# Rebuilding the routing stage of a two-block attention and expert kernel, with its bias, reciprocals and zero rows moved into the attentions

## The chip, the cores and the metric

The kernel runs on one core of a Trainium2 chip. The metric is the device time of one execution in microseconds; a profile of one execution shows the engines: PE (TensorE matmul), PEld (TensorE weight load), DVE (VectorE), ACT (ScalarE), POOL (GpSimd) and SP (SyncE, which issues the DMAs).

## The reference, cut to what matters

Eight sequences of 1024 tokens, 256 features, 16 heads of width 16, 32 experts. Four stages follow one another, each added to the running `x`:

```python
x = x + attn_a(layernorm(x))     # 4 key/value groups, relative positions
x = x + ffn(layernorm(x))        # top-1 of 32 experts, capacity 320
x = x + attn_b(layernorm(x))     # 16 full heads, with biases
x = x + ffn(layernorm(x))

# inside attn_a                              # inside ffn
scores = q @ k + q @ E[dist]                 logits = xt @ w_router
out = softmax(scores) @ v                    top1, gate = argmax, max of softmax(logits)
return out @ Wo.T                            pos = rank of the token within its expert
                                             slot = top1 * 320 + pos  (if pos < 320)
                                             y = (silu(buf @ wg) * (buf @ wu)) @ wd
                                             return xt + gate * y[slot]
```

The argument of `ffn` is the normalized row, and it is also added to the result.

## The kernel before, in words

The program is a row of stages with a barrier between them: `project` A, `attend` A, `after_attention` A (the routing stage), `experts` A, `project` B, `attend` B, `after_attention` B, `experts` B, `combine`. Tile names begin with the stage: `Aa_`, `Ba_` for the attentions, `Ao_`, `Bo_` for the routing stages.

**attend** works through 64 units (a sequence, a group of four heads and one half of the queries, 512 columns) of 8 windows (128 keys each): 512 windows. In a window PE makes four score tiles `pE` (128 keys by 512 queries, one for each head, L679 in A and L671 in B, from 50 rows of `qs` and `ks`: three parts of 16 and two rows that hold the negated maximum), ACT exponentiates each into `probs` (L849), and PE multiplies the four `probs` of the window before with the values into `pO` (`weigh`, L751). Thirteen windows ahead PE also makes the tiles `pM` (L726, L714; 48 rows), from which DVE takes the maxima (L787, L790). Scores stand in rows 0 to 63 for even heads and 64 to 127 for odd ones; a score matmul and a maximum matmul on the other half stand side by side in the program. `pE` is a ring of 4 PSUM banks, `pM` one of 3. A unit ends with `copy_out` (L870), by which ACT copies `pO` to `osb`; the first `weigh` of the next unit waits for it, since there is one `pO`. SP then stores the four heads and, apart, the row of sums (`store_out`, L642). Attention A also makes relative rows `rel` (L738, L857), and adds near blocks by transposes (L694).

Every engine has its own program, written by `windows`, which walks an index `k` and lets each step run for window `k + ahead`. The order of an engine's work is thus set by the list of (ahead, every, step) that it gets. Of ACT's list: `[(0, 1, exp(0)), (-WIN - 1, WIN, copy_out), (0, 1, exp(1)), ...]`, with WIN = 8: the copy of a unit stands behind the first exponential of the second window of the next unit.

**after_attention** works through 16 chunks of 512 tokens. It first loads all sums, inverts them on DVE (L983) and stores them for a broadcast load. Then for each chunk: SP loads `osl` and the reciprocals `den`; DVE multiplies them (`divide`, L1031); PE projects (`project_out`, L1137); DVE adds the residual (`add`, L1040), takes mean and variance, waits for ACT's square root (L1117) and normalizes into `xn` (L158, in `normalize_steps`); POOL adds `xn` to `X` (`add_normalized`, L1064); PE turns `xn` (L1146), ACT copies it (L1122), PE makes the logits (`route`, L1155); DVE chooses the expert (`choose`, L1004 to L1013); PE counts (L1164 to L1169); DVE ranks (`rank`, L1021 to L1026); POOL makes the slot numbers (`place`, L1082 to L1090) and sends the rows off with four indirect DMAs (`scatter`, L1095). In B, POOL also adds the output bias to `X` (L1068). `chunk_loop` sets the order on each engine by (lag, step), with a hardware loop on all engines but POOL. DVE's order is divide of chunk c+2, add and normalize of c, choose of c-1, rank of c-2.

Of the kernel before, what the change touches and what calls it, by code (L numbers as in the profile page):

```python
# [16 lines left out]
F32 = mybir.dt.float32  # L17
# [414 lines left out]
K2M = K2 + 2  # L432
# [7 lines left out]
RING = 4  # L440
MAXRING = 3
# [68 lines left out]
def attend(nc, kind, Q, K, V, OV, DN, emb, RR, MD, identF):  # L510
# [8 lines left out]
    names = "pe_full pe_free max_full max_free nm_ready ms_hi ms_ready md_out probs_used ot_copied"  # L519
# [4 lines left out]
    NV = 1 if A else HG  # L524
    at_ring = ring_places(A)
    with ExitStack() as ctx:
# [10 lines left out]
        osb = sb("osb", [P, 2, HALF])  # L537
        nm = sb("nm", [P, 2, HG * 4])
        ms = sb("ms", [P, 2, HG * 4], F32R)
        mT = sb("mT", [2 * HG * 4, P], F32R)  # L540
        mpart = sb("mpart", [P, 2, HG * 4, 3 if A else 2])
        if A:
            rel = sb("rel", [P, NREL2], F32R)
# [8 lines left out]
        with nc.Block() as block:  # L552
            @block.vector
            def _(dve):
                nc.vector.memset(ks[32:64, :, :, :].bitcast(F32), 1.0)
                nc.vector.memset(ks[96:128, :, :, :].bitcast(F32), 1.0)
# [16 lines left out]
        def reduced(u, h, qb):  # L573

            return 4 * (WIN * u + 4 * (h // 2) + qb) + 4 - 2 * (h % 2)

        with nc.Block() as block:
            @block.sync
            def _(sp):
# [53 lines left out]
                def load_max(g):  # L633
# [3 lines left out]
                    for p in range(2):  # L637
                        row = 64 * p + K2
# [16 lines left out]
                for k in range(2):
                    sp.wait_ge(s["od_out"][k], 16 * (HG + 1) * UNITS // 2)

            @block.tensor
            def _(pe):
# [40 lines left out]
                def maximum(odd, half):  # L700
                    def step(g):
                        u, w, (_, _, qh) = place(g)
                        h, qb, row = 2 * (w // 4) + odd, w % 4, 64 * odd
                        at = reduced(u, h, qb) - 2 + half
                        out = pM[:, at % MAXRING, :]
# [4 lines left out]
                        wait(pe, s["max_free"], at - MAXRING + 1)  # L710
                        query = qs[row:row + K2, u % BODY, h // 2, qb * P:(qb + 1) * P]
                        keys = ks[row:row + K2, (u // 2) % 3]
# [15 lines left out]
                        last.then_inc(s["max_full"], 1)  # L728
# [44 lines left out]
            def _(dve):  # L773
                def maximum(g):
# [6 lines left out]
                    for odd in (1, 0):  # L781
                        h = 2 * (w // 4) + odd
                        at = h * 4 + qb
                        first, second = (pM[:, (reduced(u, h, qb) - 2 + half) % MAXRING, :] for half in range(2))

# [3 lines left out]
                        if not A:  # L789
                            nc.vector.reduce_max(mpart[:, u % 2, at, 1:2], second, AX.X).then_inc(s["max_free"], 1)  # L790
                            continue
# [9 lines left out]
                    if w % 4 == 3:  # L801
                        dve.wait_ge(s["max_free"], 4 * (g + 1))
                        of = slice(2 * (w - 3), 2 * (w + 1))
                        nc.vector.reduce_max(nm[:, u % 2, of], mpart[:, u % 2, of, :], AX.X,
                                             negate=True).then_inc(s["nm_ready"], 1)
                    if w == WIN - 1:
                        dve.wait_ge(s["nm_ready"], 2 * (u + 1))
# [7 lines left out]
                windows([(LEAD_MAX, 1, maximum)])  # L815
# [22 lines left out]

# [599 lines left out]
```

## Time and profile before

| | us |
|---|---|
| runs of the kernel before: median (lowest to highest of 3) | 5261.52 (5242.74 to 5307.24) |
| the profiled execution: its time, its span | 5238.72, 5236.7 |
| attention A, window 310 to 2282 of the span | 1972 |
| routing A, 2304 to 2555 | 251 |
| attention B, 3143 to 4572 | 1429 |
| routing B, 4603 to 4866 | 263 |

Over the span PE is busy 86%, DVE 69%, ACT 52%, POOL 29%. These are averages over stages with different limits, so each stage is read by itself. A row of the timeline is: start (us), duration (us), engine, line, operation, output and inputs, count, and in brackets the idle time of that engine just before it and what ended it. A count above 1 means that like instructions were merged into one row.

### The profile page before, as it was taken

Reading aid. Unit: us, or ns where it says so; the run is one execution under the profiler, and the core shown is the slowest. Engines: PE = TensorE matmul, PEld = TensorE weight load, DVE = VectorE, ACT = ScalarE, POOL = GpSimd, SP = SyncE. Lnnn points to the kernel's source line nnn. Section 1 sums busy time; section 2 is a strip of 40 time slices with the busy share of each in tenths; the row PEclk is TensorE's granted clock in tenths of the full one; section 3 lists DMA queues with packets and bytes.
Section 4 is the critical chain, followed back from the end, with each engine's and each line's share of the span. In section 5 each row is a group of like instructions: output and inputs, shape, how many; then the busy total and the mean of one; then the engine's idle time right before and its main releaser. Section 6 shows DMA issues by size and latency. Waiting matters only on the chain. (4 is left out here: it accounts for less than half of the span.)

```text
span 5236.7 us, 80162 instructions
## 1 busy us (share of the span) xinstructions
PE 4495.4 (86%) x26090; PEld 2392.0 (46%) x26090; DVE 3615.4 (69%) x8541; ACT 2743.5 (52%) x5260; POOL 1498.7 (29%) x1726
## 2 busy tenths in 40 slices
PE   7589999999999999956697869999999999855792
PEld 4345555555555555535465533333333333344561
DVE  5477776777776776738323868999999999678122
ACT  2257776676676776630111217777777777701110
POOL 3344444444444444406301830000000000057004
PEclk8779998999998998977798979999999999976896
DMA  6687887888777787634353752222222222132455
GB/s 204 193 262 241 244 243 224 245 242 243 230 242 226 236 252 236 209 85 157 116 177 117 274 185 49 56 52 56 56 55 57 57 57 57 27 122 71 154 178 156
DMA packets 580291, 830.34 MB, mean 159 GB/s; under 512 B 65399, under 2 KB 464751, under 8 KB 579928
## 3 DMA queue, kind: packets, MB, share of 16 engines
q1 hardware_dynamic: 567640, 793.03, 50.8%
q0 software_dynamic: 12288, 32.80, 2.0%
q8 instruction: 187, 3.06, 0.2%
q14 instruction: 176, 1.44, 0.1%
HBM read 466.57 MB, written 359.68 MB: 158 GB/s over the span
## 5 line engine op out<-in xcount | busy, mean ns | idle before, releaser
L849 ACT ACTIVATE Aa_probs<-Aa_pE 128x512 f32<-128x512 f32 x2048 | 1127.6, 602 | 601.0 <-PE Aa_pE L694 481.8
L849 ACT ACTIVATE Ba_probs<-Ba_pE 128x512 f32<-128x512 f32 x2048 | 1065.2, 605 | 284.6 <-PE Ba_pE L671 284.0
L787 DVE TENSOR_REDUCE Aa_mpart<-Aa_pM 128x1 f32<-128x512 f32 x1024 | 705.6, 689 | 538.3 <-PE Aa_pM L726 529.4
L726 PE MATMUL Aa_pM<-Aa_ks,Aa_qs 48*128 48x512 f32 (+3 forms) x2688 | 871.5, 415 | 6.3 <-DMA Aa_ks<-ka_parts 2.6
L714 PE MATMUL Ba_pM<-Ba_ks,Ba_qs 48*128 48x512 f32 x2048 | 761.0, 455 | 111.5 <-DMA Ba_ks<-kb_parts 34.0
L787 DVE TENSOR_REDUCE Ba_mpart<-Ba_pM 128x1 f32<-128x512 f32 x1024 | 701.8, 685 | 124.5 <-PE Ba_pM L714 121.7
L790 DVE TENSOR_REDUCE Ba_mpart<-Ba_pM 128x1 f32<-128x512 f32 x1024 | 696.7, 680 | 0.0
L679 PE MATMUL Aa_pE<-Aa_qs,Aa_ks 50*128 50x512 f32 (+3 forms) x2048 | 678.2, 397 | 2.9 <-DMA Aa_qs<-maxima 2.9
L751 PE MATMUL Aa_pO<-Aa_probs,Aa_vals 128*32 128x512 f32 x4096 | 586.7, 646 | 75.4 <-ACT Aa_osb L870 42.7
L671 PE MATMUL Ba_pE<-Ba_qs,Ba_ks 50*128 50x512 f32 x2048 | 613.6, 420 | 0.0
L679 PEld LDWEIGHTS Aa_pE<-Aa_qs,Aa_ks 50*128 50x128 f32 x2048 | 357.5, 197 | 539.5 <-ACT Aa_probs L849 470.7
L751 PE MATMUL Ba_pO<-Ba_probs,Ba_vals 128*32 128x512 f32 x4096 | 548.1, 607 | 1.1 <-ACT Ba_osb L870 0.6
L836 POOL TENSOR_TENSOR Aa_near<-Aa_near,Aa_nm 128x1152 f32<-128x1152 f32 x256 | 539.2, 2106 | 0.0
L671 PEld LDWEIGHTS Ba_pE<-Ba_qs,Ba_ks 50*128 50x128 f32 x2048 | 341.5, 186 | 424.8 <-ACT Ba_probs L849 323.5
L797 DVE CUSTOM_DVE_ANT_0 Aa_near<-Aa_pM,Aa_bias 128x384 f32<-128x384 f32 (+1 forms) x1024 | 526.3, 514 | 7.2 <-DMA Aa_bias<-relative_rows 7.2
L714 PEld LDWEIGHTS Ba_pM<-Ba_ks,Ba_qs 48*128 48x128 f32 x2048 | 346.1, 187 | 345.5 <-DVE Ba_mpart L787 300.6
L726 PEld LDWEIGHTS Aa_pM<-Aa_ks,Aa_qs 48*128 48x128 f32 x2688 | 458.2, 200 | 23.9 <-DVE Aa_mpart L787 7.2
L694 PE MATMUL Aa_pE<-identF,Aa_near 128*128 128x128 f32 x2816 | 462.0, 292 | 0.0
L1100 POOL IOTA Bo_eint<- 128x32 int32 x1 | 0.2, 154 | 1502.5 <-POOLq L63 1502.5
L822 POOL COPY Aa_relsb<-Aa_relsb 128x256 f32<-128x256 f32 x512 | 195.6, 400 | 755.0 <-ACT Aa_relsb L857 754.7
L694 PEld LDWEIGHTS Aa_pE<-identF,Aa_near 128*128 128x128 f32 x2816 | 304.8, 144 | 175.5 <-issue 165.5
L857 ACT COPY Aa_relsb<-Aa_pE 128x508 f32<-128x508 f32 x512 | 301.2, 589 | 75.7 <-PE Aa_pE L738 54.6
(247 smaller groups left out, 5308.7 us busy)
## 6 DMA issues: line engine op xcount, KB each, us to landing
Aa_bias<-relative_rows SPq DMA_DIRECT2D x512, 384.0 KB, 5.3
relative_rows<-Aa_relsb SPq DMA_DIRECT2D x512, 382.0 KB, 4.4
Aa_qs<-q_parts SPq DMA_DIRECT2D x384, 64.0 KB, 3.0
Aa_ks<-ka_parts SPq DMA_DIRECT2D x192, 128.0 KB, 5.4
Ba_qs<-q_parts SPq DMA_DIRECT2D x384, 64.0 KB, 2.3
Ba_ks<-kb_parts SPq DMA_DIRECT2D x192, 128.0 KB, 4.3
q_parts<-Ap_parts SPq DMA_DIRECT2D x32, 512.0 KB, 2.8
vb<-Bp_vs SPq DMA_DIRECT2D x32, 512.0 KB, 3.9
```

The source lines that it names most:

```text
L671: nc.tensor.matmul(out, keys[:, h // 2, w * P:(w + 1) * P], qs[row:row + K2M, u % BODY, h // 2, :], start=True, stop=True).then_inc(s["pe_ ...
L679: last = nc.tensor.matmul(out[:, cols], keys[:, v, w * P:(w + 1) * P], qs[row:row + K2M, u % BODY, h // 2, cols], start=True, stop=True)
L694: last = nc.tensor.transpose(pE[:, at_ring["s", g, n] % RING, b * P:(b + 1) * P], near[:, u % BANDS, HEADS[n], b, (r + 1) * P:(r + 2) * P] ...
L714: last = nc.tensor.matmul(out, query, keys[:, h // 2, half * HALF:(half + 1) * HALF], start=True, stop=True)
L726: last = nc.tensor.matmul(out[:, (c % 4) * P:(c % 4 + m) * P], query, keys[:, v, first * P:(first + m) * P], start=True, stop=True)
L751: last = nc.tensor.matmul(pO[h * VW:(h + 1) * VW, :], vals[:, jj, w, 0 if A else h, :], probs[:, g % 2, h, :], start=(w == 0), stop=(w == ...
L787: nc.vector.reduce_max(mpart[:, u % 2, at, 0:1], first, AX.X).then_inc(s["max_free"], 1)
L790: nc.vector.reduce_max(mpart[:, u % 2, at, 1:2], second, AX.X).then_inc(s["max_free"], 1)
L797: nc.vector.tensor_tensor_reduce(out=near[:, u % BANDS, h, qb, lo:lo + len(blocks) * P], in0=second[:, far:HALF], in1=bias[:, r % BIASES, ...
L836: last = nc.gpsimd.tensor_tensor(three, three, m[:, rest].unsqueeze(2).broadcast_to([P, 3, 3 * P]), ALU.add)
L849: nc.scalar.activation(probs[:, g % 2, HEADS[n], :], pE[:, at_ring["s", g, n] % RING, :], ACT.Exp).then_inc(s["pe_free"], 1)
L857: nc.scalar.copy(relsb[:, g % 4, :, 0:NREL2], pE[:, at_ring["r", g] % RING, 0:2 * NREL2] .rearrange("p (q c) -> p q c", q=2)).then_inc(s[" ...
```

## The change

What it does, by place:

- **Rows.** A score matmul contracts 64 rows and a maximum matmul 62, where it was 50 and 48. Rows 48 to 61 of `qs` are zero, from a memset at the start of each attention; the two rows of the maximum move to 62 and 63.
- **Attention A.** `copy_out` stands one window earlier on ACT, behind `exp(1)` of the first window of the next unit.
- **Attention B.** The ring of `pE` has 3 banks and that of `pM` 4. DVE reduces two banks of `pM` with one instruction, straight into `nm`, in place of two reductions and a third over the parts.
- **Both attentions.** A unit's `osb` is stored by one DMA, sums included. After each four units (a body) SP loads the sums, DVE inverts them (128x64), and SP stores them; the stage ends when the last are stored. In B, POOL adds the output bias to `X` at the stage's start.
- **Routing.** No loading and inverting of sums, no bias. ACT normalizes (`Identity` with scale and bias, four of 128x256) and makes `X` plus `xn` from `X` alone by a second set of four, scale increased by 1. DVE makes the scales in three small instructions, and one instruction for `is_ge` and the product. Every engine's order is written out, without a loop; `den` has four slots.

```diff
-K2M = K2 + 2
+KZ = 62
+K2M = KZ + 2
...
-RING = 4
-MAXRING = 3
+    RING, MAXRING, PARTS = (4, 3, 2) if A else (3, 4, 1)
...
+                for half in (32, 96):
+                    nc.vector.memset(ks[half:half + 32, :, :, :].bitcast(F32), 1.0)
+                    nc.vector.memset(qs[half:half + 32, :, :, :].bitcast(F32), 0.0)
...
+                    sp.dma_start(OV[body, qh, jj], osb[:, u % 2, :]).then_inc(s["od_out"][u % 2], 16)
...
+                           (-BODY * WIN - 5, BODY * WIN, load_sums), (-BODY * WIN - 11, BODY * WIN, store_inverse)])
...
+                        elif half == 0:
+                            wait(pe, s["max_free"], (bank - MAXRING) // 2 + 1)
...
+                            dve.wait_ge(s["max_full"], reduced(u, h, qb))
+                            nc.vector.reduce_max(nm[:, u % 2, at:at + 1], both, AX.X, negate=True).then_inc(s["max_free"], 1)
+                            continue
...
+                windows([(LEAD_MAX, 1, maximum), (-BODY * WIN - 9, BODY * WIN, invert)])
...
+                if residual:
+                    pool.wait_ge(s["bias_row"], 16)
+                    for t in range(0, NT, CT):
+                        rows = residual[0][:, t:t + CT, :]
+                        nc.gpsimd.tensor_tensor(rows, rows, bo[:, :].unsqueeze(1).broadcast_to([P, CT, D]), ALU.add)
...
-                        + [(0, 1, exp(0)), (-WIN - 1, WIN, copy_out), (0, 1, exp(1)), (0, 1, exp(2)), (0, 1, exp(3)), (LEAD_TURN, WIN, copy_max)])
+                        + [(0, 1, exp(0))] + ([] if A else [(-WIN - 1, WIN, copy_out)]) + [(0, 1, exp(1))]
+                        + ([(-WIN, WIN, copy_out)] if A else [])
+                        + [(0, 1, exp(2)), (0, 1, exp(3)), (LEAD_TURN, WIN, copy_max)])
...
-                chunk_loop(dve, [(2, divide), (0, add), (-1, choose), (-2, rank)], BN)
+                in_steps((0, add), (2, divide), (0, scales), (-1, choose), (-2, rank))
...
+                def scales(c):
+                    r = rstd[:, c % 2]
+                    dve.wait_ge(s["dev"], c + 1)
+                    nc.vector.reciprocal(r[:, 2, :], r[:, 1, :]).then_inc(s["rec"], 1)
...
-                chunk_loop(pool, ([] if A else [(2, add_bias)]) + [(-2, place), (-2, scatter), (0, add_normalized)], BN, loop=False)
+                in_steps((-2, place), (-2, scatter))
...
+                        last = nc.scalar.activation(xn[:, c % BN, t, :], X[:, c * CT + t, :], ACT.Identity,
+                                                    bias=r[:, 3, t:t + 1], scale=r[:, 2, t:t + 1])
...
-                chunk_loop(act, [(0, copy_turned), (1, root)], BN)
+                in_steps((0, root), (0, normalize), (0, add_normalized), (0, copy_turned))
...
-                chunk_loop(pe, [(1, project_out), (0, turn), (0, route), (-1, count)], BN)
+                in_steps((1, project_out), (-1, route), (-2, count), (0, turn))
```

On ACT in attention A, around a unit's end, the rows before are (L857 copies relative rows, L849 is an exponential, L870 is `copy_out`):

```order
L857 COPY Aa_relsb<-Aa_pE 128x2x254
L849 ACTIVATE Aa_probs<-Aa_pE 128x512 x4
L857 COPY Aa_relsb<-Aa_pE 128x2x254
L849 ACTIVATE Aa_probs<-Aa_pE 128x512
L870 COPY Aa_osb<-Aa_pO 128x512
L849 ACTIVATE Aa_probs<-Aa_pE 128x512 x3
```

and of the changed kernel (L896, L888 and L909 are the same three):

```order
L896 COPY Aa_relsb<-Aa_pE 128x2x254
L888 ACTIVATE Aa_probs<-Aa_pE 128x512 x4
L896 COPY Aa_relsb<-Aa_pE 128x2x254
L888 ACTIVATE Aa_probs<-Aa_pE 128x512 x2
L909 COPY Aa_osb<-Aa_pO 128x512
L888 ACTIVATE Aa_probs<-Aa_pE 128x512 x2
```

Each window has four exponentials. Before, the copy splits the four of the second window of the next unit; now it splits those of the first, in which PE issues the last `weigh` of the ended unit. Within its window it has moved from behind one exponential to behind two.

On PE in routing A, one step of a chunk before (`project_out`, `turn`, `route`, `count`):

```order
L1137 MATMUL Ao_pW<-Ao_woT,Ao_osl 128x256 x8
L1146 MATMUL Ao_pT<-identF,Ao_xn 128x128 x8
L1155 MATMUL Ao_pL<-Ao_wr,Ao_xT 128x32 x8
L1164 MATMUL Ao_pC<-Ao_onehot,Ao_upper 128x128
L1166 MATMUL Ao_pC<-Ao_onehot,Ao_allone 128x96
L1166 MATMUL Ao_pC<-Ao_onehot,Ao_allone 128x64
L1166 MATMUL Ao_pC<-Ao_onehot,Ao_allone 128x32
L1169 MATMUL Ao_pC<-Ao_onehot,Ao_allone 128x32 x4
```

and in the changed kernel:

```order
L1162 MATMUL Ao_pW<-Ao_woT,Ao_osl 128x256 x8
L1180 MATMUL Ao_pL<-Ao_wr,Ao_xT 128x32 x8
L1188 MATMUL Ao_pC<-Ao_onehot,Ao_upper 128x128
L1190 MATMUL Ao_pC<-Ao_onehot,Ao_allone 128x96
L1190 MATMUL Ao_pC<-Ao_onehot,Ao_allone 128x64
L1190 MATMUL Ao_pC<-Ao_onehot,Ao_allone 128x32
L1193 MATMUL Ao_pC<-Ao_onehot,Ao_allone 128x32 x4
L1171 MATMUL Ao_pT<-identF,Ao_xn 128x128 x8
```

The transposes now close the step, so the next chunk's projection stands between them and the `route` that needs ACT's copy of them; `route` and `count` are of one chunk earlier than before.

## Rows read from the trace of the kernel before

**Rows 1.** Busy time by window: us, busy (count) per engine, granted clock, DMA share, GB/s.

```profile
310.00:2282.00 1972.00, 1895.08 (x12686) 993.94 (x12684) 1396.29 (x4243) 1367.95 (x2666) 845.70 (x994) 0.94 0.76 230
3143.00:4572.00 1429.00, 1349.10 (x8264) 540.65 (x8262) 1277.38 (x2248) 1103.93 (x2175) 0.00 (x0) 0.99 0.23 53
```

**Rows 2.** Timeline of attention A at the end of one unit.

```profile
524.52 1.07 PE L751 MATMUL Aa_pO<-Aa_probs,Aa_vals 128*32 128x512 f32 x8
...
527.97 0.62 ACT L870 COPY Aa_osb<-Aa_pO 128x512 f32<-128x512 f32 x1
528.64 1.07 PE L751 MATMUL Aa_pO<-Aa_probs,Aa_vals 128*32 128x512 f32 x8 [1.32 <-ACT Aa_osb L870]
```

**Rows 3.** Waits, 316 to 2270: who waited for whom, us, times, longest.

```profile
PE Aa_pO L751 <- ACT Aa_osb L870: 42.7, 32, 1.9
PE Aa_pO L751 <- issue: 27.4, 31, 0.9
```

**Rows 4.** Unit copies of A: all (duration, first and last start), and one start.

```profile
L870 ACT COPY Aa_osb<-Aa_pO x64: 580/596/621, 345.1 to 2280.6; 128x512 f32<-128x512 f32 x64
...
468.94 0.62 ACT L870 COPY Aa_osb<-Aa_pO 128x512 f32<-128x512 f32 x1
```

**Rows 5.** Busy time by window: A's lead, and a later stretch of A.

```profile
276.00:316.00 40.00, 36.00 (x113) 22.80 (x114) 34.47 (x109) 11.60 (x20) 20.98 (x26) 0.50 0.97 310
836.00:876.00 40.00, 39.81 (x199) 20.28 (x197) 21.69 (x66) 20.31 (x39) 13.64 (x16) 0.63 0.65 190
```

**Rows 6.** Timeline of attention B, one window.

```profile
3800.24 0.49 PE L671 MATMUL Ba_pE<-Ba_qs,Ba_ks 50*128 50x512 f32 x1
3800.77 2.06 ACT L849 ACTIVATE Ba_probs<-Ba_pE 128x512 f32<-128x512 f32 x4 [0.17 <-PE Ba_pE L671]
3800.80 0.69 DVE L787 TENSOR_REDUCE Ba_mpart<-Ba_pM 128x1 f32<-128x512 f32 x1 [0.24 <-PE Ba_pM L714]
3801.41 0.68 DVE L790 TENSOR_REDUCE Ba_mpart<-Ba_pM 128x1 f32<-128x512 f32 x1
3801.55 0.50 PE L714 MATMUL Ba_pM<-Ba_ks,Ba_qs 48*128 48x512 f32 x1
3801.98 1.07 PE L751 MATMUL Ba_pO<-Ba_probs,Ba_vals 128*32 128x512 f32 x8
3802.98 0.49 PE L671 MATMUL Ba_pE<-Ba_qs,Ba_ks 50*128 50x512 f32 x1
```

**Rows 7.** Timeline of routing A, one chunk on DVE and POOL; a later chunk.

```profile
2397.63 1.21 DVE L1040 TENSOR_TENSOR X<-Ao_xin,Ao_pW 128x1024 f32 x1
2402.09 1.42 DVE L158 TENSOR_SCALAR Ao_xn<-X,Ao_mv,Ao_rstd 128x256 f32 x4
2404.76 3.08 DVE L1009 TENSOR_TENSOR Ao_w<-Ao_w,Ao_ei 128x128 f32<-128x128 f32 x1
2405.32 2.36 POOL L1064 TENSOR_TENSOR X<-X,Ao_xn 128x1024 f32<-128x1024 f32 x1
2411.16 1.21 DVE L1040 TENSOR_TENSOR X<-Ao_xin,Ao_pW 128x1024 f32 x1
...
2525.80 0.29 DVE L1009 TENSOR_TENSOR Ao_w<-Ao_w,Ao_ei 128x128 f32<-128x128 f32 x1
```

**Rows 8.** Busy time by window: one chunk of routing A.

```profile
2397.30:2410.85 13.55, 9.17 (x49) 7.51 (x50) 11.16 (x27) 1.22 (x2) 8.84 (x14) 0.75 0.49 155
```

**Rows 9.** Timeline of routing B, two neighbouring chunks.

```profile
4689.24 1.21 DVE L1040 TENSOR_TENSOR X<-X,Bo_pW 128x1024 f32 x1
...
4705.08 1.21 DVE L1040 TENSOR_TENSOR X<-X,Bo_pW 128x1024 f32 x1
```

**Rows 10.** Timeline: a memset of attention A, and the start of routing A.

```profile
248.03 5.18 DVE L556 MEMSET Aa_ks<- 32x6144 f32 x1 [1.32 <-issue]
...
2296.59 6.55 DVE L983 RECIPROCAL Ao_dens<-Ao_dens 128x1024 f32<-128x1024 f32 x1 [4.25 <-DMA Ao_dens<-denominators]
2316.01 1.23 DVE L1031 TENSOR_TENSOR Ao_osl<-Ao_osl,Ao_den 128x1024 f32<-128x1024 f32 x1 [12.76 <-DMA Ao_den<-reciprocals]
```

More of the change, by code:

```diff
@@ L783, in maximum @@
                         at = h * 4 + qb
-                        first, second = (pM[:, (reduced(u, h, qb) - 2 + half) % MAXRING, :] for half in range(2))
+                        bank = 2 * reduced(u, h, qb) // PARTS - 2
+                        first, second = (pM[:, (bank + half) % MAXRING, :] for half in range(2))
+                        if not A:
+                            both = pM[:, bank % MAXRING:bank % MAXRING + 2, :].rearrange("p a k -> p (a k)")
+                            dve.wait_ge(s["max_full"], reduced(u, h, qb))
+                            nc.vector.reduce_max(nm[:, u % 2, at:at + 1], both, AX.X, negate=True).then_inc(s["max_free"], 1)
+                            continue
                         dve.wait_ge(s["max_full"], reduced(u, h, qb) - 1)
@@ L813, in maximum, with invert @@
                                                 ALU.subtract).then_inc(s["ms_ready"], 1)
-                windows([(LEAD_MAX, 1, maximum)])
+                def invert(g):
+                    body = g // (BODY * WIN)
+                    dve.wait_ge(s["sums_in"], 16 * (body + 1))
+                    wait(dve, s["rd_out"], 16 * (body - 1))
+                    nc.vector.reciprocal(inv[:, body % 2, :], sums[:, body % 2, :]).then_inc(s["inverted"], 1)
+                windows([(LEAD_MAX, 1, maximum), (-BODY * WIN - 9, BODY * WIN, invert)])
             @block.gpsimd
@@ L980, in _, with load_x @@
+                def load_x(c):
+                    b, half = divmod(c, 2)
+                    wait(sp, s["added"], c - 1)
+                    sp.dma_start(xin[:, c % 2, :, :], x_dram[b, half * HALF:(half + 1) * HALF, :]
+                                 .rearrange("(t p) d -> p t d", p=P)).then_inc(s["x_in"][c % 2], 16)
+                in_steps((3, load), *([(2, load_x)] if A else []))
             @block.vector
             def _(dve):
-                dve.wait_ge(s["dn_in"], 16)
-                nc.vector.reciprocal(dens[:, :, :], dens[:, :, :]).then_inc(s["inverted"], 1)
@@ L999, in _, with over_e, divide @@
                 dve.wait_ge(s["set"], 1)
-                def choose(c, slot, half, b, body):
+                def over_e(ap):
+                    return ap.unsqueeze(2).broadcast_to([P, CT, E])
+                def divide(c):
+                    dve.wait_ge(s["o_in"][c % BN], 32 * (c // BN + 1))
+                    dve.wait_ge(s["d_in"][c % BN], 32 * (c // BN + 1))
+                    nc.vector.tensor_tensor(osl[:, c % BN, :, :], osl[:, c % BN, :, :], den[:, c % BN, :, :],
+                                            ALU.mult).then_inc(s["divided"], 1)
@@ L1136, in project_out, with turn @@
                         for g in range(2):
-                            last = nc.tensor.matmul(pW[:, half, t, :], osl[:, slot, g, t * P:(t + 1) * P],
+                            last = nc.tensor.matmul(pW[:, c % 2, t, :], osl[:, c % BN, g, t * P:(t + 1) * P],
                                                     woT[:, g, :], start=(g == 0), stop=(g == 1))
                     last.then_inc(s["wo_mm"], 1)
-                def turn(c, slot, half, b, body):
+                def turn(c):
                     pe.wait_ge(s["xn_ready"], c + 1)
```

303 lines of the change are left out of this document (146 added, 157 removed).

## The prediction

> **What bounds the kernel now.** I read the busy time by stage first, then the waits of each long stage, then the timeline of a few windows and chunks; the stages differ in what ends last, so each has its own sum.
>
> In attention A, PE is busy 1895 of 1972 us, at a mean granted clock of 0.94; in attention B 1349 of 1429 us, at 0.99 [rows 1]. Two things cost PE time in A. At the end of a unit the first multiplication of the next one waits for the copy that ACT makes of `pO`: in the timeline the `weigh` at 524.52 is followed by one at 528.64, after 1.32 us of idle PE, because the copy at 527.97 stood behind an exponential of the next window [rows 2]. Over the stage these waits are 42.7 us in 32 places and 27.4 us in 31 others, 70 in all [rows 3]. The second is the clock. From 836 to 876 it was 0.63 on the mean although PE was busy 39.8 of 40 us, so part of it passed at 1.2 GHz instead of 2.4 [rows 5]. What that costs is read from the units: two successive units without a fall take 527.97 - 468.94 = 59.03 us [rows 2, 4]; the 63 intervals between the first and the last copy take 2280.6 - 345.1 = 1935.5 us [rows 4], while 31.5 such pairs would take 1859.4. So 76 us are lost to falls, a low count, since the last two units have no maxima to make and are shorter. In the granted clock the falls begin shortly behind the unit copies with the longer wait. In the lead of A, with PE busy 36 of 40 us on matmuls of 48 rows alone, the clock is at 0.50, that is at 1.2 GHz all the time [rows 5].
>
> In B a window takes 3802.98 - 3800.24 = 2.74 us, and one chain fills it: first score and maximum pair, 0.56 us to the first reduction; the reduction, 0.69; 0.06 to the last maximum matmul at 3801.55, which waits for one of the three banks of `pM`; 0.43 to `weigh`; 1.00 to the next window [rows 6].
>
> In routing A a chunk takes 2411.16 - 2397.63 = 13.53 us, in routing B 4705.08 - 4689.24 = 15.84 [rows 7, 9]. Of 13.55 us DVE is busy 11.16, PE 9.17, POOL 8.84, ACT 1.22, at a clock of 0.75 [rows 8]. DVE goes from one instruction to the next almost without a break, so it sets the cadence. One of its instructions, L1009, takes 3.08 us while POOL adds `xn` for 2.36 us, and 0.29 us in a later chunk where POOL is not adding [rows 7].
>
> **The change, part by part.**
>
> *Attention A, the copy.* Behind `exp(1)` of the first window the copy waits only for the last `weigh`, which PE issues in the same window, and it is over a full window before the next `weigh` wants `pO`. Queued behind it on ACT are `exp(2)` and `exp(3)`, late by at most its 0.62 us; ACT is busy 1368 of 1972 us [rows 1], so that is made up soon where near blocks slow PE, less soon where all blocks are far. Upper bound 70 us, lower 35 (half of the 63 places give nothing). I take 58.
>
> *Attention A, the clock.* The wait ahead of the falls goes, and the filled rows add work to the matmuls that stood alone when the clock was low. Lower bound 0, upper 76. In B, with the same widths and no such wait, the mean is 0.99 [rows 1], which speaks for the upper end: I take 70. That 62 and 64 rows run no longer than 48 and 50 I bound by the pairs of B: a row more is no column more, and both sizes stay within one half of the array, so I add nothing.
>
> *Memsets.* Two more of 4096 elements for each attention. One of 6144 takes 5.18 us after a gap of 1.32 [rows 10]: 4096/6144 x 5.18 + 1.32 = 4.8 each, nothing hides them, 9.5 for each attention: +19.
>
> *Attention B, the rings.* With four banks the pair for the second head writes where the window before has been reduced, so the last maximum matmul no longer waits for this window's first reduction. What is late next is the last score: with three banks of `pE` it waits for the first exponential of its own window. That starts at 0.53 and takes between 2.06/4 = 0.52 and the 0.60 of an equal copy [rows 4, 6]; with 0.06 it is done at 1.19, then 0.43 and 1.00 as before: 2.62 us, a gain of 0.12. DVE now has two reductions of 1024 in each window. Two of 512 start 0.61 apart, so one of 1024 should take 1.22; an addition of 1024 takes 1.21 [rows 6, 7]: 2.44 a window, below 2.62. If it took 0.69 + 0.68, DVE would need 2.74 and nothing would be won. So 0 to 0.12; nearest is the addition of the same width, I take 0.12 x 512 = 60. The eight inversions of 128x64 cost, by the reciprocal's 6.55 us for 1024 [rows 10], 0.4 us each, 3 us of DVE in a stage where it has room: +2. POOL does its bias additions beside the lead, where it had nothing to do (POOL busy 0 in B [rows 1]).
>
> *Routing, the start.* Between the load of the sums and the first `divide` lie 4.25 + (2316.01 - 2296.59) = 23.7 us [rows 10]. The new start has one wait for the first `osl` and `den`, 6.5 us by halving the 12.76 that the first `divide` waited [rows 10]. Added at the attention's end, for the last body: load of the sums (the 4.25 that it took here), inversion 0.4, store about 3; one DMA in place of five gives back about 2. So 23.7 - 6.5 - 5.7 = 11.5, taken as 12, bounds 6 and 17, twice: -24.
>
> *Routing, a chunk.* DVE loses the four of L158 (1.42), 3.08 - 0.29 = 2.8 with POOL's additions gone, and one comparison (about 0.3); it gains two instructions of 0.2. 13.53 - 1.42 - 2.8 - 0.3 + 0.4 = 9.4. ACT gets eight instructions of 256, each below the 0.60 of a copy of 512 and above half of it: 2.4 to 4.8 us, I take 3.6, with the 1.22 about 5 of the chunk. POOL is left with 6.5 busy. PE has the same work, 9.2, and `route` no longer stands idle behind ACT's copy. The largest is 9.4; for the round trip between DVE, ACT and PE I add 0.5 and take 9.9. Bounds 9.2 (PE) and 13.5 (no gain). About 12 of the 16 chunks in A and 11 in B pass at their cadence, the others at the start and the end: 12 x 3.63 = 44 and 11 x 5.94 = 65.
>
> On ACT the Trainium skill speaks against the move: "ScalarE: Activation LUTs", Rules for kernel authors, sends additions and multiplications to VectorE, which is faster per element. By that page's figures (186 ns, 93 for each of two pointer operands, 0.833 ns an element) one instruction would be 0.59 us, an estimate, and the sum for a chunk 4.7 instead of 3.6. The trace has no such instruction; either leaves ACT below DVE, so the sum stays.
>
> **Sum.** -58 - 70 + 19 - 60 + 2 - 24 - 44 - 65 = -300. From the profiled 5238.7 us that is 4939; that execution is 22.8 us (0.4%) below the median of the runs, so I forecast 4939 x 1.0044 = 4960.
>
> **The rivals.**
>
> 1. *The falls of the clock stay.* They would if something other than the copy's wait lets the clock go, the far windows themselves for instance. For it: in A's lead PE is busy and at 1.2 GHz [rows 5]. Against: B's 0.99. Time: 4960 + 70 = 5030.
> 2. *A chunk is set by the chain over ACT.* `add_normalized` stands before `copy_turned` on ACT, so PE's next `route` is late if eight instructions take long. By the Trainium skill's rule above it is here that ACT would be the wrong engine. At 12.5 us a chunk, 2.6 more in 23 chunks: 5020. Against: the projection, half of PE's step, stands between `turn` and `route`.
> 3. *B's rings give nothing,* because a reduction over two banks takes 1.37: 5020.
> 4. *Slower than before.* Three banks of `pE` make scores and exponentials take turns: if each score waited for the exponential before it, a window of four would take four times (0.53 + 0.60), 4.5 us, with 512 x 1.9 us more. From 3.4 us a window on it would outweigh all else and make the kernel slower by 2%. Against: only the last score waits for an exponential of its own window. At 3.5 us: 5410.
> 5. *Several of 1 to 3 together:* 5100 to 5180, no change that can be told.
>
> **How the numbers follow.** Chances: forecast 0.61 (its own range 4890 to 5020), falls stay 0.15, chain over ACT 0.10, rings 0.06, several 0.05, slower 0.03. The range 4870 to 5060 takes in the forecast and the first three rivals, and leaves out the last two and the ends. A change of 2% (105 us) is what a measurement can tell here from none; the first four cases lie beyond it: faster 0.92, same 0.05, slower 0.03.
>
> **What would show it.** Copy: no wait on `Aa_osb` in front of `weigh`, and two units in about 57 us. Clock: A at 0.98 or above. B: units of 21.4 us, reductions of 1024 at 1.2. Routing: `add` every 9.9 us in both, L1052 (the new product) at 0.3, and the first `divide` some 23 us after the last unit copy instead of 35. Memsets: two of about 3.5 us in each attention. Wrong would be falls without a wait before them, reductions of 1.37, or `route` waiting for ACT's copy in each chunk.

## The result, and the profile after

The changed kernel takes 4862.82 us (median of 4 runs, 4861.18 to 4881.07) against 5262.48 in the same runs: a ratio of 0.923, 95% interval 0.919 to 0.927. It is faster by 400 us, where 300 were forecast (4960), and it falls 7 us below the stated range (4870 to 5060). The profiled executions differ by 377 us of span:

| stretch (us) | before | after | gain | forecast |
|---|---|---|---|---|
| attention A, first to last unit copy | 1935.5 | 1785.3 | 150.2 | 128 |
| attention B, first to last unit copy | 1397.1 | 1327.8 | 69.3 | 60 |
| last unit copy to first `divide`, A + B | 69.5 | 46.8 | 22.7 | 24 |
| routing, first `divide` to first expert output, A + B | 553.0 | 405.8 | 147.2 | 109 |
| leads: start to first copy of A, `Bp_parts` to first copy of B | 441.1 | 454.1 | -13.0 | -19 |
| inversions inside the attentions | | | (above) | -2 |
| the rest | | | 0.9 | 0 |

The direction is as forecast and every stage moved the way that was said, but three of the long ones gave more than their terms. Busy time by window, attention A and then attention B (columns as in [rows 1]):

```profile
310.00:2134.00 1824.00, 1807.96 (x12689) 954.51 (x12689) 1401.49 (x4265) 1368.15 (x2669) 849.43 (x997) 1.00 0.83 254
2938.00:4292.00 1354.00, 1298.45 (x8259) 512.29 (x8257) 1195.33 (x1139) 1103.46 (x2173) 0.00 (x0) 1.00 0.25 62
```

The granted clock in A went from 0.94 to 1.00, as in B. The end of a unit of A [rows 2], and all unit copies [rows 4]:

```profile
516.40 1.06 PE L775 MATMUL Aa_pO<-Aa_probs,Aa_vals 128*32 128x512 f32 x8
517.54 0.63 ACT L909 COPY Aa_osb<-Aa_pO 128x512 f32<-128x512 f32 x1
...
519.30 1.06 PE L775 MATMUL Aa_pO<-Aa_probs,Aa_vals 128*32 128x512 f32 x8
```

```profile
L909 ACT COPY Aa_osb<-Aa_pO x64: 585/586/627, 346.8 to 2132.1; 128x512 f32<-128x512 f32 x64
```

The copy ends 1.13 us before the next `weigh`, whose row shows no wait; [rows 3] have no counterpart. Two units take 56.8 to 57.0 us, against 59.03, and no fall is left. In B, the unit copies of the kernel before and of the changed kernel, and one window [rows 6]:

```profile
L870 ACT COPY Ba_osb<-Ba_pO x64: 580/580/585, 3172.6 to 4569.7; 128x512 f32<-128x512 f32 x64
L909 ACT COPY Ba_osb<-Ba_pO x64: 579/580/585, 2962.4 to 4290.2; 128x512 f32<-128x512 f32 x64
```

```profile
3703.21 0.50 PE L691 MATMUL Ba_pE<-Ba_qs,Ba_ks 64*128 64x512 f32 x1
...
3704.01 2.35 DVE L813 TENSOR_REDUCE Ba_nm<-Ba_pM 128x1 f32<-128x1024 f32 x2 [0.35 <-PE Ba_pM L737]
3704.39 0.49 PE L691 MATMUL Ba_pE<-Ba_qs,Ba_ks 64*128 64x512 f32 x1 [0.17 <-ACT Ba_probs L888]
3704.81 1.07 PE L775 MATMUL Ba_pO<-Ba_probs,Ba_vals 128*32 128x512 f32 x8
3705.81 0.49 PE L691 MATMUL Ba_pE<-Ba_qs,Ba_ks 64*128 64x512 f32 x1
```

The window takes 2.60 us, and the last score waits for an exponential of its window, as foreseen. The lead of B:

```profile
2866.09 5.18 DVE L561 MEMSET Ba_ks<- 32x6144 f32 x1 [11.06 <-issue]
2872.07 3.47 DVE L562 MEMSET Ba_qs<- 32x4096 f32 x1 [0.80 <-issue]
...
2889.76 36.89 POOL L877 TENSOR_TENSOR X<-X,Ba_bo 128x1024 f32<-128x1024 f32 x16 [32.74 <-DMA Ba_bo<-in_L_attn_b_bo_dram]
...
2919.68 2.39 DVE L838 CAST Ba_ms<-Ba_nm 128x16 fp32r<-128x16 f32 x1
...
2922.10 2.26 DVE L840 TENSOR_TENSOR Ba_ms<-Ba_nm,Ba_ms 128x16 fp32r<-128x16 f32 x1
```

Two instructions on 16 elements take over 2 us while POOL adds the bias. In routing A, one chunk and part of the next, then the busy time of two chunks [rows 7, 8]:

```profile
2200.23 1.21 DVE L1020 TENSOR_TENSOR X<-Ao_xin,Ao_pW 128x1024 f32<-128x1024 f32 x1
...
2205.10 2.07 ACT L1133 ACTIVATE Ao_xn<-X,Ao_rstd 128x256 f32<-128x256 f32 x4 [1.29 <-DVE Ao_rstd L1042]
...
2207.23 1.97 PE L1171 MATMUL Ao_pT<-identF,Ao_xn 128*128 128x128 f32 x8 [2.98 <-ACT Ao_xn L1133]
...
2207.49 1.21 DVE L1020 TENSOR_TENSOR X<-Ao_xin,Ao_pW 128x1024 f32<-128x1024 f32 x1
...
2208.99 4.42 PE L1162 MATMUL Ao_pW<-Ao_woT,Ao_osl 128*128 128x256 f32 x16
2209.23 1.01 ACT L1140 COPY Ao_xT<-Ao_pT 128x1024 f32<-128x1024 f32 x1
...
2213.24 1.87 PE L1180 MATMUL Ao_pL<-Ao_wr,Ao_xT 128*128 128x32 f32 x16
...
2215.15 0.29 DVE L1047 TENSOR_REDUCE Ao_small<-Ao_pL 128x4 f32<-128x128 f32 x1 [2.83 <-PE Ao_pL L1180]
...
2216.12 3.62 PE L1162 MATMUL Ao_pW<-Ao_woT,Ao_osl 128*128 128x256 f32 x16
...
2217.70 1.21 DVE L1020 TENSOR_TENSOR X<-Ao_xin,Ao_pW 128x1024 f32<-128x1024 f32 x1
```

```profile
2217.70:2234.90 17.20, 14.18 (x97) 13.10 (x96) 13.61 (x47) 10.41 (x20) 11.95 (x24) 0.90 0.73 243
```

Chunks take 7.26 and 10.21 us here, a short one and a long one in turn; over the 15 intervals between additions the mean is 8.7 us in A and 8.5 in B, together 8.6, where 9.9 was forecast. In the chunk of 7.26 no DVE row shows a wait. In the long one PE first waits 2.98 us for ACT's normalized rows, so the projection and `route` come late, and DVE waits 2.83 us for `route`. Over the 13 chunks from 2181 to 2300 these waits are:

```profile
DVE Ao_small L1047 <- PE Ao_pL L1180: 21.2, 7, 4.2
PE Ao_pT L1171 <- ACT Ao_xn L1133: 19.6, 7, 3.0
```

### The profile page after: what moved, and what is told of

It reads as the page before. It is cut to its first block and busy times, and to the rows that moved or that the text cites. A ratio compares the mean times of both kernels' runs of the same rounds, so it can differ in the third digit from the quotient of the medians.

```text
span 4859.4 us, 78132 instructions
## 1 busy us (share of the span) xinstructions
PE 4305.6 (89%) x26090; PEld 2297.0 (47%) x26090; DVE 3387.3 (70%) x7327; ACT 2869.8 (59%) x5516; POOL 1409.4 (29%) x1694
## 5 line engine op out<-in xcount | busy, mean ns | idle before, releaser
L888 ACT ACTIVATE Aa_probs<-Aa_pE 128x512 f32<-128x512 f32 x2048 | 1120.6, 605 | 445.8 <-PE Aa_pE L714 400.1
L813 DVE TENSOR_REDUCE Ba_nm<-Ba_pM 128x1 f32<-128x1024 f32 x1024 | 1204.4, 1218 | 133.6 <-PE Ba_pM L737 133.6
L888 ACT ACTIVATE Ba_probs<-Ba_pE 128x512 f32<-128x512 f32 x2048 | 1065.8, 605 | 238.0 <-PE Ba_pE L691 230.3
L737 PE MATMUL Ba_pM<-Ba_ks,Ba_qs 62*128 62x512 f32 x2048 | 818.7, 473 | 47.8 <-DMA Ba_ks<-kb_parts 44.0
L749 PE MATMUL Aa_pM<-Aa_ks,Aa_qs 62*128 62x512 f32 (+3 forms) x2688 | 839.9, 397 | 5.8 <-DMA Aa_ks<-ka_parts 2.2
L691 PE MATMUL Ba_pE<-Ba_qs,Ba_ks 64*128 64x512 f32 x2048 | 746.8, 446 | 52.9 <-ACT Ba_probs L888 23.2
L699 PE MATMUL Aa_pE<-Aa_qs,Aa_ks 64*128 64x512 f32 (+3 forms) x2048 | 648.4, 376 | 4.6 <-DMA Aa_qs<-maxima 3.0
L691 PEld LDWEIGHTS Ba_pE<-Ba_qs,Ba_ks 64*128 64x128 f32 x2048 | 338.0, 185 | 637.4 <-ACT Ba_probs L888 553.9
L699 PEld LDWEIGHTS Aa_pE<-Aa_qs,Aa_ks 64*128 64x128 f32 x2048 | 336.3, 184 | 509.9 <-ACT Aa_probs L888 491.5
L870 POOL TENSOR_TENSOR Aa_near<-Aa_near,Aa_nm 128x1152 f32<-128x1152 f32 x256 | 539.2, 2106 | 0.0
L749 PEld LDWEIGHTS Aa_pM<-Aa_ks,Aa_qs 62*128 62x128 f32 x2688 | 431.7, 188 | 28.4 <-DVE Aa_mpart L816 10.0
L737 PEld LDWEIGHTS Ba_pM<-Ba_ks,Ba_qs 62*128 62x128 f32 x2048 | 342.9, 187 | 99.2 <-issue 45.8
L896 ACT COPY Aa_relsb<-Aa_pE 128x508 f32<-128x508 f32 x512 | 302.8, 592 | 84.3 <-PE Aa_pE L762 60.3
L821 DVE TENSOR_REDUCE Aa_mpart<-Aa_pM 128x1 f32<-128x128 f32 (+1 forms) x1024 | 320.3, 313 | 0.0
```

The costliest lines, as they stand in the source:

```text
L691: nc.tensor.matmul(out, keys[:, h // 2, w * P:(w + 1) * P], qs[row:row + K2M, u % BODY, h // 2, :], start=True, stop=True).then_inc(s["pe_ ...
L699: last = nc.tensor.matmul(out[:, cols], keys[:, v, w * P:(w + 1) * P], qs[row:row + K2M, u % BODY, h // 2, cols], start=True, stop=True)
L737: last = nc.tensor.matmul(out, query, keys[:, h // 2, half * HALF:(half + 1) * HALF], start=True, stop=True)
L749: last = nc.tensor.matmul(out[:, (c % 4) * P:(c % 4 + m) * P], query, keys[:, v, first * P:(first + m) * P], start=True, stop=True)
L813: nc.vector.reduce_max(nm[:, u % 2, at:at + 1], both, AX.X, negate=True).then_inc(s["max_free"], 1)
L821: nc.vector.reduce_max(mpart[:, u % 2, at, 1:2], second[:, 0:far], AX.X)
```

## The experiments

Each edit is to the changed kernel, unless it says "kernel before". Stage times come from each run's profile.

### What ended the falls in attention A

**48 and 50 rows again.**

```diff
-KZ = 62
+KZ = K2
```

> The changed kernel with the maximum matmuls back on 48 rows and the scores on 50; the copy of pO stays at its new place. Theory 1 (the prediction's: the wait for the copy lets the clock fall): no falls, attention A from its first to its last unit copy as in the changed kernel, 1785 us, granted clock 0.99, total 4863. Theory 2 (the filled rows hold the clock): the falls come back, 76 us of them (by the units of the kernel before), so A takes about 1861, two units some 57 us where no fall lies and more elsewhere, total about 4940. B, at 0.99 before with 48 rows, is the same by both: 21.1 us a unit.

A took 1785.2 us, with this window at full clock on 48 rows (before: 0.63 in [rows 5], with two thirds of the matmuls):

```profile
836.00:876.00 40.00, 39.85 (x288) 21.38 (x290) 30.97 (x96) 30.75 (x61) 19.30 (x22) 1.00 0.79 253
```

Theory 1 holds: without the wait, 48 rows suffice in A. The total was 4886.38 (4 runs), 24 more than the changed kernel's: 10 of it in B, whose last unit took 28.95 instead of 18.42 us, because the clock fell there. Two stretches, behind and before the beginning of that fall, and the last unit of the kernel before:

```profile
4290.00:4320.00 30.00, 27.35 (x90) 6.75 (x89) 0.00 (x0) 15.58 (x30) 0.00 (x0) 0.51 0.03 9
4260.00:4290.00 30.00, 27.05 (x165) 9.47 (x157) 13.23 (x13) 24.00 (x48) 0.00 (x0) 1.00 0.03 10
...
4540.00:4570.00 30.00, 28.53 (x174) 9.23 (x166) 1.53 (x5) 27.66 (x57) 0.00 (x0) 1.00 0.03 6
```

The last row is the kernel before, on 50 rows too but with four banks of `pE`: the clock held, and its last unit took 15.51 us. So 50 rows alone do not start the fall; it came with 50 rows and three banks together. Most of the rest lies in the first projection, which no edit touches and which ends up to 15 us earlier or later from one execution to another (at 215.8 us in the changed kernel's profile, at 229.9 in this one).

**The copy back at its old place, rows filled.**

```diff
-+ [(0, 1, exp(0))] + ([] if A else [(-WIN - 1, WIN, copy_out)]) + [(0, 1, exp(1))]
-+ ([(-WIN, WIN, copy_out)] if A else [])
++ [(0, 1, exp(0)), (-WIN - 1, WIN, copy_out), (0, 1, exp(1))]
```

> The changed kernel with the copy of pO in attention A back where it was, a window later and ahead of the second exponential; the filled rows stay. Both theories expect the waits of weigh for the copy back, 70 us in all. Theory 1: the falls come back with them, 76 us, so A takes about 1931 from first to last unit copy, total about 5010. Theory 2: no falls, A about 1855, granted clock 0.99, total about 4933.

4948.97 us (4 runs); A took 1874.6. The unit copies, and the waits from 316 to 2270:

```profile
L909 ACT COPY Aa_osb<-Aa_pO x64: 580/596/621, 348.9 to 2223.5; 128x512 f32<-128x512 f32 x64
...
PE Aa_pO L775 <- ACT Aa_osb L909: 42.6, 32, 1.9
PE Aa_pO L775 <- issue: 27.3, 31, 0.9
```

This lies between the two theories. The waits are all back, 70 us of them, and 31.5 clean pairs of 59.03 are 1859, so by the prediction's low count only some 15 us of the 76 of falls came back. Most falls now add about 1 us to a unit (32.4 instead of 31.2 to 31.4); one in the last unit adds 6. Filled rows shorten falls; in A they are not needed where nothing starts one.

**Both undone.** The two edits together.

> The changed kernel with both undone in attention A: 48 and 50 rows, and the copy of pO at its old place. Both theories: A as in the kernel before, 1935 us from first to last unit copy with the granted clock at 0.94, total about 5013. If A stays clearly under that, another part of the change (one store of the sums in place of five) has a share in A's gain.

Median 5065.95 (5 runs), and 5018.74 to 5165.35 in four more. All are above the 5013 that both theories expected, so that forecast missed. The two traces are of executions of 5205.97 and 5152.01 us, far above the median, and no reading rests on them. Against the run before it (4948.97), the lowest of the nine is 70 us longer; since some 10 us of that can lie in B's last unit, the filled rows are worth some 60 us or more in A as long as the wait stays.

**The kernel before, with the copy alone moved.** The edit of the change to ACT's list, nothing else.

> The kernel before with one part of the change alone: attention A's copy of pO at its new place, rows and all else as they were. Theory (the copy's wait is the whole cause in A, falls included): first to last unit copy of A 1785 us instead of 1935, no falls, total 150 to 180 us below the kernel before in the same runs, ratio 0.966 to 0.971. Rival (the filled rows or the shorter stores have a share): A stays above 1800.

5093.13 us against 5266.83, ratio 0.969 (0.965 to 0.972): 174 us from one entry of a list. A took 1781.9, without a fall:

```profile
L870 ACT COPY Aa_osb<-Aa_pO x64: 586/587/627, 352.1 to 2134.0; 128x512 f32<-128x512 f32 x64
...
310.00:2134.00 1824.00, 1809.76 (x12704) 953.80 (x12703) 1402.46 (x4268) 1368.45 (x2670) 850.98 (x998) 1.00 0.84 250
```

The theory holds. The runs now lie within 15 us of one another (5090.57 to 5105.14); of the 11 of the kernel before beside them, ten spread over 49 us (5237.10 to 5286.27).

### Attention B

**Four banks of `pE` and three of `pM`, two reductions of 512.**

```diff
-RING, MAXRING, PARTS = (4, 3, 2) if A else (3, 4, 1)
+RING, MAXRING, PARTS = (4, 3, 2) if A else (4, 3, 2)
```

(and `PARTS == 2` in place of `A` where the parts are reduced)

> The changed kernel with attention B's banks as before: four of pE, three of pM, and two reductions of 512 for each head and window. The prediction's theory (the last maximum matmul waits for a bank again): the 63 intervals of unit copies take about 1397 us as in the kernel before, against 1328; total about 4932. Rival (the filled rows or the copies have a share in B's gain of 69 us): B lands between 1328 and 1397, and what is missing to 1397 is theirs.

4943.70 us; 1398.0 between the first and the last copy of B, as in the kernel before. Rows and copies have no share:

```profile
L912 ACT COPY Ba_osb<-Ba_pO x64: 580/580/585, 2973.6 to 4371.6; 128x512 f32<-128x512 f32 x64
```

**The new banks, two reductions of 512:** `(3, 4, 2)` for B.

> The changed kernel with B's banks as changed (three of pE, four of pM), but two reductions of 512 in place of one of 1024. The prediction's theory: the banks alone give the gain, as two reductions start 0.61 us apart and four of them fill 2.44 of a window of 2.64; a unit stays at 21.1 us, total 4863. Rival: the single reduction has a share (one handover in place of two); a unit lies between 21.1 and the 22.2 of four and three banks, total up to 4932.

4874.40 us; 1327.6 between the copies. The banks alone give the gain:

```profile
L912 ACT COPY Ba_osb<-Ba_pO x64: 580/580/585, 2978.6 to 4306.2; 128x512 f32<-128x512 f32 x64
```

### The routing chunk

**The kernel before, loops written out.**

```diff
-def chunk_loop(eng, stages, n, loop=True):
+def chunk_loop(eng, stages, n, loop=False):
```

> The kernel before with its routing loops written out on every engine, nothing else. The chunk sum of the prediction took 13.53 us as DVE's work and priced the end of the loop at nothing, though DVE was busy only 11.2 of them. Theory A (the missing term is the loop: between dependent instructions DVE had gaps of 0.13 to 0.63 us, in all 2.3 us a chunk, against 0.5 in the run with the normalization on DVE and no loop): a chunk falls by about 1.9 us, to 11.6 in routing A and 13.9 in B; over 12 and 11 chunks 44 us, against the kernel before in the same runs a ratio of 0.992. Theory B (the gaps belong to the waits of the old order, not to the loop): 13.5 and 15.8 stay, ratio 1.00.

A chunk took 11.60 us in A and 13.89 in B, as theory A has it; the two routing stages together are 36 us shorter. The total, 5252.97 against 5267.34 (ratio 0.994, 0.991 to 0.998), shows less: the falls of A differ between executions, and in this profile they cost 25 us more than in that of before. DVE in one chunk:

```profile
2409.89 1.21 DVE L1040 TENSOR_TENSOR X<-Ao_xin,Ao_pW 128x1024 f32<-128x1024 f32 x1
2411.14 1.40 DVE L146 BATCH_NORM_STATS2 Ao_stats<-X 128x6 f32<-128x256 f32 x4
...
2415.96 0.29 DVE L1009 TENSOR_TENSOR Ao_w<-Ao_w,Ao_ei 128x128 f32<-128x128 f32 x1
...
2417.40 2.73 DVE L1024 TENSOR_TENSOR Ao_w<-Ao_w,Ao_onehot 128x128 f32<-128x128 f32 x1
...
2421.50 1.21 DVE L1040 TENSOR_TENSOR X<-Ao_xin,Ao_pW 128x1024 f32<-128x1024 f32 x1
```

Behind the addition DVE goes on after 0.04 us. In the loop, the kernel before had this:

```profile
2399.47 1.41 DVE L146 BATCH_NORM_STATS2 Ao_stats<-X 128x6 f32 x4 [0.63 <-DVE X L1040]
...
2403.95 0.29 DVE L1005 TENSOR_TENSOR Ao_LG<-Ao_pL,Ao_small 128x128 f32 x1 [0.24 <-DVE Ao_small L1004]
```

And of the comparisons and ranks it is now L1024 in most chunks that is held up while POOL adds.

**Normalization on DVE**, addition on ACT as changed.

```diff
+                        last = nc.vector.tensor_scalar(xn[:, c % BN, t, :], X[:, c * CT + t, :], mv[:, c % 2, t, 0:1],
+                                                       r[:, 2, t:t + 1], ALU.subtract, ALU.mult)
...
-in_steps((0, root), (0, normalize), (0, add_normalized), (0, copy_turned))
+in_steps((0, root), (0, add_normalized), (0, copy_turned))
```

> The changed kernel with the normalization on DVE again, four instructions that took 1.42 us before; ACT keeps the addition. If DVE sets the cadence, a chunk takes 8.6 + 1.4 = 10.0 and the total is 4863 + 32 = 4895. Rival: DVE is busy only 6.9 of 8.6 us and waits for route in every second chunk; then the 1.4 us fill that wait, and since ACT needs 2.07 for the same work, xn is ready earlier: 8.6 or less, total 4863 or less.

4861.33 us, the same. Chunks take 8.56 each, evenly:

```profile
2231.89 1.21 DVE L1020 TENSOR_TENSOR X<-Ao_xin,Ao_pW 128x1024 f32<-128x1024 f32 x1
...
2240.45 1.21 DVE L1020 TENSOR_TENSOR X<-Ao_xin,Ao_pW 128x1024 f32<-128x1024 f32 x1
```

The 1.4 us fill the wait for `route` (2.83 in the long chunk above): from 2205 to 2291 DVE is now busy 80.5 of 85.8 us. That ACT normalizes is worth nothing in time.

**Addition on POOL** (`nc.gpsimd.tensor_tensor` of `X` and `xn`, behind `scatter`), first with DVE's wait for it one chunk later:

> The changed kernel with the addition of xn to X on POOL again, 2.36 us a chunk there. The prediction's theory: DVE's instructions are held up while POOL adds, as the comparison of 3.08 us was, 2.1 to 2.8 us a chunk: 10.7 to 11.4 us, total 4911 to 4927. Rival: what was held up was that one comparison alone, which the change replaces; then 8.6, total 4863, since POOL is busy 6 of 8.6 us and the addition lies beside the rest.

4936.04 us, 11.25 a chunk; but DVE waited 20.2 us in five chunks for that addition, by a wait that the edit left in, which says nothing on either theory. Without it:

```diff
-                    wait(dve, s["moved_on"], c - 1)
+                    wait(dve, s["xn_ready"], c - 1)
```

> As the run with the addition on POOL, but DVE's aggregation no longer waits for POOL's addition of the chunk before (it waits for xn instead, and ACT waits for the addition four chunks back): in that run 20.2 us of waits in 5 chunks, 4 us a chunk, lay there and not in held-up instructions. Theory A (DVE's instructions are held up while POOL adds, as the prediction priced with 2.8 us a chunk): a chunk takes 8.6 + 2 to 2.8 = 10.6 to 11.4, total 4910 to 4927. Theory B (only the wait that I had put in cost that run its 73 us): 8.6 to 9.0, the latter if POOL itself (9.0 us of work a chunk in that run) becomes the bound; total 4863 to 4873.

4930.26 us (4 runs), 10.4 a chunk, just under theory A's bounds. Beside 22 of the 32 additions one small DVE instruction is held up until POOL is done:

```profile
2268.45 3.06 DVE L1042 TENSOR_SCALAR Ao_rstd<-Ao_rstd 128x4 f32<-128x4 f32 x1
2269.11 2.36 POOL L1119 TENSOR_TENSOR X<-X,Ao_xn 128x1024 f32<-128x1024 f32 x1
...
2279.39 2.48 POOL L1119 TENSOR_TENSOR X<-X,Ao_xn 128x1024 f32<-128x1024 f32 x1
...
2279.79 2.10 DVE L1040 SCALAR_TENSOR_TENSOR Ao_rstd<-Ao_mv,Ao_rstd 128x4 f32<-128x4 f32 x1
```

**PE's order as before**, `in_steps((1, project_out), (0, turn), (0, route), (-1, count))`:

> The changed kernel with TensorE's order in the routing stage as before: project_out of the next chunk, turn, route, count of the chunk before. A chunk takes 8.6 us in the changed kernel (a pair 17.2), where 9.9 was forecast. Theory of the prediction: DVE sets the cadence and the order is worth nothing; a chunk stays at 8.6, total 4863. Rival: the new order is the term that the sum left out; route then stands behind ACT's copy in each chunk (turn 1.1 to 2.0 us, copy 1.0, route 1.9 in a row), a chunk takes 9.9 or more, total at least 4863 + 23 x 1.3 = 4893.

4877.86 us (4 runs, 4868.85 to 4881.63). Pairs take 17.36, and the two stages 4 and 5 us more from first `divide` to last `turn`: near the prediction's nothing, far from the rival's 30.

**`route` and `count` ahead of `project_out`**, `in_steps((-1, route), (-2, count), (1, project_out), (0, turn))`:

> The changed kernel with route and count ahead of project_out on PE. In the changed kernel every second chunk takes 10 us, with DVE waiting 2.8 us for route, which stands behind a projection of 4.4 us at 1.2 GHz (2.5 at full clock). Theory A (the order makes the wait): route starts behind ACT's copy, 3 us earlier, the pair falls from 17.2 towards 15.3, total 4863 - 2 x 7 x 1.9 = 4836. Theory B (the projection is only moved behind, and the next add waits for it instead): 17.2 or more, total 4863 or above.

4878.20 us; pairs take 17.35. Theory B holds: DVE's wait moves from `route` to the projection, and is 2.3 us there:

```profile
2245.28 1.22 DVE L1020 TENSOR_TENSOR X<-Ao_xin,Ao_pW 128x1024 f32<-128x1024 f32 x1 [2.28 <-PE Ao_pW L1162]
```

The 2.5 us that theory A took for a projection at full clock stand in no run: the one at 2216.12 in the changed kernel took 3.62, and of the 4.42 only the first four of 16 multiplications, 0.43 us apart instead of 0.22, passed at 1.2 GHz.

### The leads

**One memset over 128 partitions, and B's bias additions two at a time behind each unit's maxima.**

```diff
-                for half in (32, 96):
-                    nc.vector.memset(ks[half:half + 32, :, :, :].bitcast(F32), 1.0)
-                    nc.vector.memset(qs[half:half + 32, :, :, :].bitcast(F32), 0.0)
+                nc.vector.memset(ks[:, :, :, :].bitcast(F32), 1.0)
+                nc.vector.memset(qs[:, :, :, :].bitcast(F32), 0.0)
...
+                        if t % (2 * CT) == 0:
+                            pool.wait_ge(s["ms_ready"], t // (2 * CT) + 1)
```

> A version meant to beat the changed kernel: rows of ones and zeros filled by one memset over all 128 partitions in place of two over 32 (rows 0 to 47 and the maxima are overwritten by the loads), and the additions of B's bias on POOL two at a time behind each unit's maxima instead of all in B's lead, where two instructions of DVE took 2.39 and 2.26 us, against 0.17 in the kernel before. If a memset's time goes by elements in a partition, 5.18 + 3.47 + 1.32 + 0.80 = 10.8 us are saved in each attention, and 4.3 in B's lead: total 4863 - 26 = 4837. If it goes by all elements, a memset takes four times as long, 14 and 21 us, and the kernel is slower by up to 34 us.

4844.96 us (6 runs, all below those of the changed kernel). Both kernels again, in the same runs:

> The version with one memset over 128 partitions for two, and B's bias additions spread: its first profile took 10.8 us less for the memsets in each attention and 0.17 us again for the two instructions that POOL had held up. So 26 us below the changed kernel in the same runs, 4837; the first six runs had a median of 4845.

4846.71 us (6 runs) against 4873.72 for the changed kernel (6 runs): 27 us less, where 26 were expected. `Bp_parts` to first `weigh` in B takes 70.8 us, as in the kernel before, instead of 85.5:

```profile
2858.56 5.18 DVE L560 MEMSET Ba_ks<- 128x6144 f32 x1 [11.07 <-issue]
2864.54 3.47 DVE L561 MEMSET Ba_qs<- 128x4096 f32 x1 [0.80 <-issue]
...
2901.49 0.17 DVE L837 CAST Ba_ms<-Ba_nm 128x16 fp32r<-128x16 f32 x1
```

This version beats both kernels.

## Why the prediction was right, and where it was wrong

The direction and the mechanisms of A, B and the start of routing held; the time fell out of the range because of three steps of the sum. The chunk was taken as 9.9 us and measured 8.6, 38 us in the two stages; copy and clock in A were 22 us too small; and the factor behind the sum took 21 us away from the gain.

**Copy and clock in A (58 + 70): mechanism right, size too small.** Together they gave 150 us, their upper bounds of 70 and 76 and 4 us more. The 58 took something off for places where ACT could not make up its lateness; the waits of `weigh` for the copy are all gone, and those for an exponential rose only from 4.2 us in 5 places to 6.9 in 8. The copy alone carries all of it.

**The factor 1.0044 (+21): wrong.** It treated the 22.8 us between the profiled execution and the median as a share of the whole time. The runs point to falls: with the copy alone moved the spread goes, and the gain by the medians (174 us) is 20 us larger than by A's profiles (154). No execution near that median was profiled, and the first projection, too, differs by up to 15 us. So most of the 22.8, as far as is known, belonged to the term for the clock, not behind the sum.

**Filled rows, "I add nothing":** right for A beside the new copy, and a score of 64 rows took 0.49 us as one of 50 did. But with three banks of `pE` they hold the clock in the last unit of B: on 50 rows that unit took 10 us more, a loss which the new banks would have brought and for which the sum had no term.

**Memsets and B's bias.** The memsets were priced well: the second pair adds 8.6 us to an attention, 9.5 forecast. "POOL does its bias additions beside the lead, where it had nothing to do" missed: two small DVE instructions wait for POOL, 2.39 + 2.26 against 0.17 each, some 4.3 us of B's lead. The same profile had shown it in [rows 7], which I had used for the routing stage alone. The Trainium skill has the rule that tells which instructions these are: "SBUF — State Buffer", Who interferes with whom, has VectorE's instructions with two inputs in SBUF, and its copies, casts and scalar operations in their fast modes, contend with GpSimd, and reductions not. The traces agree: a cast and a subtraction took 2.39 and 2.26 us, and two reductions beside the same additions 2.36 as elsewhere. In the leads together 13 us were lost instead of 19, but this execution's first projection ended 5 us earlier, by chance.

**B's rings (60): right**, at 69. A unit took 21.1, 21.4 forecast; the gain is 0.15 us a window instead of 0.12.

**Routing's start (24): right**, 22.7.

**The chunk (9.9): wrong in two steps that partly offset each other.** The first is DVE's work. "DVE goes from one instruction to the next almost without a break" took 13.53 us for it, though [rows 8] had 11.16 busy, and "no loop" had no term. Written out, the loops of the kernel before give 11.60, so 1.93 us were the loop's. From the 11.16 the prediction's own terms leave 7.0 instead of 9.4, and a chunk in which DVE never waits took 7.26. The second is the round trip between DVE, ACT and PE, for which 0.5 was added: DVE waited 21.2 us for `route` in 13 chunks, 1.6 on the mean. That takes back what the normalization on ACT saves DVE, since with it on DVE a chunk takes 8.56 without these waits. Nor was the lower bound of 9.2 a bound: it was PE's busy time at a granted clock of 0.75, and at 0.90 PE was busy 14.18 / 2 = 7.1 us a chunk. The two routing stages gained 147 us instead of 109; the written-out loops alone give 36 in the kernel before.

**Rivals.** Falls that stay, reductions of 1.37 us (they took 1.2) and taking turns at `pE` did not come. The chain over ACT came in small: it makes every second chunk some 3 us longer, and not each chunk 12.5 us. Of ACT, the estimate of 0.59 us from the Trainium skill's "ScalarE: Activation LUTs", What ACT_TABLE_LOAD costs, was the better one for one instruction: 64 took 588 ns on the mean, where I had 450. But they overlap, four in 2.07 us, so eight filled some 4.1 us, between the 3.6 and the 4.7. The advice of the Trainium skill's "ScalarE: Activation LUTs", Rules for kernel authors, to keep additions and multiplications on VectorE changes nothing in time here: with the normalization on DVE the kernel took 4861.33 us, against 4862.82.

Together: 22 us in A, 9 in B, 38 in the chunks, 6 in the leads and 2 in the rest make the 77 us by which the span's gain passed 300; the factor is the other 21 of the 97 between 4960 and the measured time, to within 1 us.

**Open:** why the falls of A differ so much between executions, and how long they are at 48 rows with the wait, since the traces of that edit are of executions far above its median; and why 50 rows with three banks of `pE` let the clock fall in B's last unit.

## What to carry to other kernels

A wait of under 2 us can cost as much in clock as in itself, here 76 us or more beside 70: look at the granted clock behind it, and at how far the runs spread, before pricing its removal. Subtract from an engine's busy time, not from a cadence, and give the gaps a term of their own; a hardware loop is one source of them. Before laying an addition on POOL beside idle time, look for small DVE instructions in the same stretch.

## What the runs showed of the hardware

A memset of 128x6144 took 5.18 us and one of 128x4096 took 3.47, as much as over 32 partitions: the partitions were free. A tensor addition on POOL (2.36 us) held up one DVE instruction beside 28 of its 32 executions in the kernel before and beside 22 of 32 in the run without the wait, and not always the same one: L1009, L1024, L1042 and L1040 took 2.10 to 3.08 us in the rows shown, for 0.16 to 0.29. With the comparison L1009 replaced, others were held up; in the routing stages of the changed kernel, with the addition off POOL, none was. In B's last unit only scores and `weigh` are left: with three banks of `pE` and 50 rows the clock fell to 0.51 there, though PE was busy 27 of 30 us in the stretch before; with 64 rows it stayed at 1.00, and so it did with 50 rows and four banks. And in A the clock held on 48 rows once `weigh` no longer waited for the copy.
